# Stacking bf16 parts of keys and queries: six transfers of 16 partitions, or three of 48, 32 and 16

### Which function is being tuned?

```python
x = x + _L0_cond_ref(x, cond_1024, mask, ...)
#   scores = einsum('bhqd,bhkd->bhqk', q, k) / sqrt(16), causal, softmax, einsum with v, projection
x = x + _L1_cond_ref(cond_1024, x, W, b, alpha)
def step(h, z_t):
    gate = sigmoid(h @ Wh.T + z_t @ Wz.T + b)
    h_new = tanh(h * (1.0 - alpha) + gate * z_t)
    return (h_new, h_new)
```

### What does the change do?

The pairs are put in another order, so that pairs with the same query part are neighbours and their key parts are 0, 1, 2; 0, 1; 0. The DRAM scratch becomes window, part, column of a head, head, row. A store is three transfers (one per part) in place of one; a stack is three transfers in place of six. A run of key parts is one contiguous block of DRAM, and a run of query parts is one part read several times. The waits count accordingly.

```diff
-PAIRS = [(0, 0), (0, 1), (1, 0), (1, 1), (0, 2), (2, 0)]
+PAIRS = [(0, 0), (0, 1), (0, 2), (1, 0), (1, 1), (2, 0)]
+RUNS = [(0, 3), (3, 2), (5, 1)]
...
-        scr = {"k": dram("scr_k", [3, E, TB, B * KP], BF16), "q": dram("scr_q", [3, E, TB, B * P], BF16)}
+        scr = {"k": dram("scr_k", [QUARTERS, 3, D, H, HALF * KP], BF16),
+               "q": dram("scr_q", [QUARTERS, 3, D, H, NQ], BF16)}
...
-                width = NQ if kind == "q" else HALF * KP
-                to = scr[kind][:, m * P:(m + 1) * P, tb, hf * width:(hf + 1) * width]
+                heads = slice(m * H // EC, (m + 1) * H // EC)
                 done = f"q_stored{2 * tb + hf}" if kind == "q" else f"kq_stored{key_split(n) % 2}"
-                sp.dma_start(to.rearrange("i p n -> p i n"), parts_of(n)).then_inc(s[done], 16)
-
-            def stack(kind, tb, hf, pairs=range(len(PAIRS))):
+                for i in range(3):
+                    sp.dma_start(scr[kind][2 * tb + hf, i, :, heads].rearrange("d h n -> h d n"), parts_of(n)[:, i]
+                                 ).then_inc(s[done], 16)
+
+            def stack(kind, tb, hf):
...
-                for i in pairs:
-                    pq, pk = PAIRS[i]
-                    src = scr[kind][pk if kind == "k" else pq, :, tb, cols].rearrange("(h d) n -> d h n", d=D)
-                    to = slice(i * D, (i + 1) * D)
-                    dst = Kst[to, tb, :, cols] if kind == "k" else Qbuf[w % 3][to]
+                for first, count in RUNS:
+                    pq = PAIRS[first][0]
+                    to = slice(first * D, (first + count) * D)
+                    if kind == "k":
+                        dst, src = Kst[to, tb, :, cols], scr["k"][w, 0:count].rearrange("i d h n -> (i d) h n")
+                    else:
+                        dst = Qbuf[w % 3][to].rearrange("p h n -> p (h n)")
+                        src = scr["q"][w, pq:pq + 1].rearrange("i d h n -> i d (h n)").to_broadcast([count, D, H * NQ])
                     sp.dma_start(dst, src).then_inc(s[f"stack_{kind}{w}"], 16)
...
-                wait_once(f"stack_q{w}", 96)
+                wait_once(f"stack_q{w}", 16 * len(RUNS))
```

More of the change, by code:

```diff
@@ L315, in wait_stored @@
             if kind == "q":
-                eng.wait_ge(s[f"q_stored{2 * tb + hf}"], 16 * EC)
+                eng.wait_ge(s[f"q_stored{2 * tb + hf}"], 48 * EC)
             else:
-                eng.wait_ge(s[f"kq_stored{key_split(n) % 2}"], 16 * (key_split(n) // 2 + 1))
+                eng.wait_ge(s[f"kq_stored{key_split(n) % 2}"], 48 * (key_split(n) // 2 + 1))
         def slot_before(n):
@@ L859, in ring @@
                 wait_once("consts", CONSTS)
-                wait_once(f"stack_k{2 * qb}", 96)
-                wait_once(f"stack_k{2 * qb + 1}", 96)
-                wait_once(f"stack_q{w}", 96)
+                wait_once(f"stack_k{2 * qb}", 16 * len(RUNS))
+                wait_once(f"stack_k{2 * qb + 1}", 16 * len(RUNS))
+                wait_once(f"stack_q{w}", 16 * len(RUNS))
                 wait_once(f"ones_q{w}")
@@ L1528, in _ @@
                     first_z(m, i)
-            dve.wait_ge(s["stack_k0"], 96)
-            dve.wait_ge(s["stack_k1"], 96)
+            dve.wait_ge(s["stack_k0"], 16 * len(RUNS))
+            dve.wait_ge(s["stack_k1"], 16 * len(RUNS))
             dve.wait_ge(s["mask_stacked0"], 16)
```

### What does the profiler show before the change?

How to read it: one execution, slowest core, us unless ns; L and a number is a source line. 1 busy time by engine, 2 the same in 40 slices (tenths; PEclk the granted TensorE clock), 3 DMA queues, 4 the chain that set the end, 5 groups by cost and what they waited for, 6 DMA issues and landing times.

```text
span 534.3 us, 19772 instructions
## 1 busy us (share of the span) xinstructions
PE 450.9 (84%) x7702; PEld 342.9 (64%) x7702; DVE 329.4 (62%) x1477; ACT 212.5 (40%) x971; POOL 60.5 (11%) x111
## 2 busy tenths in 40 slices
PE   5699998998759999999999998999999976664644
PEld 3356674345547777888787877778778864543433
DVE  3368663675315666986879885655766665555553
ACT  3553663210322333225555542466654333333330
POOL 7101030100001001020100101110110020101000
PEclk9978998999865555999999998999999965555555
DMA  8776987977990010100010001001000001100002
GB/s 253 168 95 148 94 108 119 151 132 126 130 107 4 23 25 5 42 7 4 4 25 6 26 23 27 2 4 26 6 25 25 23 2 42 40 1 2 1 2 79
DMA packets 33200, 28.50 MB, mean 53 GB/s; under 512 B 8628, under 2 KB 31171, under 8 KB 33107
## 3 DMA queue, kind: packets, MB, share of 16 engines
q1 hardware_dynamic: 32915, 27.14, 29.8%
q0 software_dynamic: 192, 0.10, 0.1%
HBM read 19.22 MB, written 7.85 MB: 51 GB/s over the span
## 4 chain that ended last, share of the span: by engine, by line
PE 59%; issue 16%; DVE 10%; ACT 6%; DMA 6%; SPq 1%; POOL 1%; POOLq 0%; DVEq 0%; ACTq 0%
PE pG L1062 12%; PE pG L1042 8%; PE pV L955 6%; PE pP L885 5%; PE pS L938 4%; PE pG L1020 4%; PE pS L932 3%; PE pS L979 3%; DMA scr_q<-Qst 3%; PE pA L760 2%; DVE pA L1584 2%; PE pS L967 2%; PE pI L979 1%; DMA scr_k<-region 1%; PE pP L872 1%
## 5 line engine op out<-in xcount | busy, mean ns | idle before, releaser
L1062 PE MATMUL pG<-H,wh_parts 128*128 128x8 f16 x3060 | 129.8, 169 | 43.5 <-ACT H L1279 38.7
L1062 PEld LDWEIGHTS pG<-H,wh_parts 128*128 128x128 f16 x3060 | 115.7, 101 | 66.3 <-ACT H L1279 54.4
L1584 DVE TENSOR_TENSOR_SCAN pA<-pA,w_rec 128x32 f32<-128x32 f32 x256 | 59.1, 231 | 88.8 <-ACT pA L1274 85.6
L1274 ACT ACTIVATE pA<-pG 128x16 f32<-128x16 f32 x256 | 43.0, 168 | 168.7 <-PE pG L1062 142.7
L1578 DVE SCALAR_TENSOR_TENSOR w_rec<-Hf,leak,w_rec 128x8 f32<-128x8 f32 x512 | 97.6, 233 | 0.1
L1279 ACT ACTIVATE H<-pA 128x16 f16<-128x16 f32 x256 | 47.2, 185 | 83.3 <-DVE pA L1584 83.3
L1571 DVE TENSOR_TENSOR H<-Hf,H 128x16 f16<-128x16 f32 x255 | 47.6, 187 | 50.6 <-ACT Hf L1285 48.8
L1042 PE MATMUL pG<-wh_parts 128*128 128x256 f16 (+3 forms) x463 | 75.9, 274 | 1.0 <-issue 1.0
L675 POOL TENSOR_SCALAR w_rec<-xT 128x128 f32<-128x128 f32 x32 | 20.3, 656 | 319.4 <-ACT Hf L1285 252.0
L1231 ACT ACTIVATE region<-pS 128x512 f32<-128x512 f32 x80 | 48.3, 603 | 0.1
L1042 PEld LDWEIGHTS pG<-wh_parts 128*128 128x128 f16 x463 | 39.4, 102 | 11.0 <-issue 2.2
(11 more groups left out here) (237 smaller groups left out, 601.4 us busy)
## 6 DMA issues: line engine op xcount, KB each, us to landing
Kst<-scr_k SPq DMA_DIRECT2D x24, 258.0 KB, 10.3
scr_k<-region SPq DMA_DIRECT2D x8, 387.0 KB, 5.0
Qst<-scr_q SPq DMA_DIRECT2D x12, 256.0 KB, 13.0
att_inv<-scr_inv SPq DMA_DIRECT2D x48, 64.0 KB, 2.1
out<-region SPq DMA_DIRECT2D x8, 256.0 KB, 2.2
scr_q<-Qst SPq DMA_DIRECT2D x4, 384.0 KB, 8.4
xin<-scr_q SPq DMA_DIRECT2D x6, 256.0 KB, 8.8
xin<-in_x SPq DMA_DIRECT2D x2, 512.0 KB, 4.4
```

Source lines behind the costliest of these rows:

```text
L1062: last = pe.matmul(dst, wh_parts[:, w, k, m * P:(m + 1) * P], part[:, prev, k * B:(k + 1) * B], start=False, stop=True, skip_group_check=True)
L1584: dve.tensor_tensor_scan(arg[:, t % 2].rearrange("p a b -> p (a b)"), gate[:, t % 2].rearrange("p a b -> p (a b)"), pair.rearrange("p a b ...
```

### How fast was the old version?

| | before |
|---|---|
| device time, median of 3 runs | 531.89 us (529.35 to 548.32) |
| the profiled execution: time, span | 536.07 us, 534.3 us |
| TensorE matmul busy | 450.9 us (84%) |
| VectorE busy | 329.4 us (62%) |
| ScalarE busy | 212.5 us (40%) |
| chain that ended last, largest shares | TensorE 59%, issue 16%, VectorE 10%, ACT 6%, DMA 6% |
| the transfers on that chain | `scr_q<-Qst` 3%, `scr_k<-region` 1% |

### What did the forecast say?

Up to the recurrence's first scores the kernel was taken as bound by its transfers. A start 23 us later plus 2 us for later query stacks, on 531.9 us, gave 557 us, range 532 to 592.

### Faster or slower?

Slower: a run takes 4.5% more time than it did.

| | before | after |
|---|---|---|
| first measurement: median (lowest to highest, runs) | 531.52 us (529.35 to 548.32, 4) | 555.91 us (552.90 to 559.39, 4) |
| ratio after/before, 95% interval | | 1.0448 [1.0379, 1.0518] |
| second measurement, another chip | 546.71 us (529.81 to 559.66, 7) | 553.91 us (549.65 to 555.43, 4) |
| ratio after/before, 95% interval | | 1.021 [0.999, 1.043] |
| profiled execution of the first: time, span | 536.07 us, 534.3 us | 557.48 us, 555.7 us |

In the first measurement the change is slower; the interval of the second still includes no difference. The two differ in the kernel before, not in the changed one. Over all its 22 runs in this study the kernel before spreads from 526.6 to 559.7 us, with a median of 546.2. The ratios leave out runs that stand more than 1.5% above the fastest of their kernel, so they compare it at its best.

A forecast was written before the change was run, and what follows sets the result against it.

The forecast's parts named there:

- the confinement of the query stacks to two or three engines: Query stacks' first two transfers, repeats 3 and 2 outermost: two engines carry 528 KB of every stack.
- The assumption that a transfer is dealt to engines by its outermost dimension: All changed transfers: the outermost dimension sets the engine count, so stores use 8 engines; assumed, as no row showed it.
- The rate of 20 GB/s an engine, 27 us for the 528 KB of a stack,: Query stacks: an engine moves 20 GB/s at its fastest slice, so 528 KB take 27 us on two engines.
- a start 23 us late through the transfers: Ahead of the recurrence: two overloaded engines 17 us late, earlier stores about 5, store issues about 2, fewer stack commands return 1.
- the later query stacks "near their first use", 2 us: Inside the recurrence: later query stacks land about 27 us each, near their first use; the sum adds 2 us.
- TensorE's idle time at 145 us stays: In the recurrence: TensorE's idle time at 145 us, with the engines full, stays as in the kernel before.
- The rival, transfers spread over all engines and 524 us,: Transfers spread over all 16 engines, 16 KB rows empty the backlog at 145 to 153 us sooner: about 524 us; chance 0.11.

### Why the prediction came out at the right time with the wrong sum

Forecast were 557 us, 555.91 were measured. The direction held, and so did the confinement of the query stacks to two or three engines. Where that costs time was wrong: the forecast had nearly all of it ahead of the recurrence, the traces have it inside. Three terms of the sum were off and cancelled, and the first measurement met the kernel before mostly at its fastest; that the number is so close is luck.

**The main cause.** A query stack's first two transfers read one DRAM part three times and two times, with the repeats as outermost dimension, and so run on three and on two of 16 engines. Put back to six transfers of 16 partitions without a repeat, and with all else as changed, the kernel took 534.4 us (8 runs, 517.6 to 543.5) where the change took 554.7 (8 runs, 549.7 to 559.4; both medians over two measurements): the repeat costs 20 us. Between the first traces of the two it is 19.2 us. Lost are 15.3 from step 12 to 14, where TensorE waits 13.7 for the second window's stack, 8.2 from step 18 to 20, where denominators are queued behind the third, and 10.3 over the other steps from 14 to 34, where the change has half the clock and the other one full. Given back are 11.1 from step 6 to 8, where only the unrepeated sources leave TensorE idle, and 3.5 in smaller differences. Whether the half clock comes of the waits no run shows; in the second traces it made 4.8 us. The kernel with unrepeated sources is also 12 us under the 546.2 us of before (22 runs). In the traces nearly all of that gain is the clock from step 14 to 34 (31.2 us in place of 42.8), and no run shows that the new stores and key stacks bring it.

**What of the measured 24 us isn't the change.** The first measurement met the kernel before mostly in runs near 530 us. The trace of before taken there has TensorE at 2.4 GHz from 64 to 95 us, nearly without a break. The change, and the kernel before in another trace, have 1.2 GHz there, and that trace of before ends 10.8 us later. Between traces with the same fall, before and after are 545.2 and 555.7 us. The difference to step 255 is 10.6 us: 3.7 lost up to step 4, 9.4 given back from step 6 to 8, 4.9 more given back up to step 12 (that trace of before has a second idle stretch of 3.4 us there), 13.8 lost from step 12 to 14, 6.9 from step 18 to 20, 0.5 elsewhere. A second trace of the change ended at 551.1 us. So the change itself costs 6 to 11 us, and the rest of the 24 is the clock.

**The assumption that a transfer is dealt to engines by its outermost dimension** held for the stacks. While the first stack moves the engines' share is 0.19, three of 16, and while TensorE waits for the second it is 0.19 again. The 0.06 at 96 to 100 us is what had queued behind the first stack, which had landed by 94.0: the last key store lands at 98.7. The Trainium skill (DMA: Bandwidth & Descriptors, Rules for kernel authors) says that a leading zero-stride broadcast of c copies confines a transfer to at most c engines. This trace agrees, with 0.19 for three copies. It held for the stores of queries and keys too: by the semaphore records each of the changed ones lands in eight parts, with one more record right after it is issued, and each store of before in 16.

**The rate of 20 GB/s an engine, 27 us for the 528 KB of a stack,** was near. The first stack's rows of 16 KB move from 69.3 to 93.5 us, 24 us. The second stack is issued from 145.5 us on and the wait for it ends at 178.7, 33 us; two stacks, 1,056 KB on each of two engines, are through near 198 us, 20 GB/s.

**The step that failed first: a start 23 us late through the transfers.** It added up the engines' time as if they never idled. They did, since the second window's keys wait for TensorE: at 96 to 100 us one engine was at work. The key stack behind the first query stack is issued at 100.1 us, and at 100.2 in the trace of before with the same fall of the clock, so that query stack's 24 us on few engines cost the start nothing there. In the trace the start is 13.1 us late. But 10.6 of these are there when TensorE ends its last long projection ahead of the maxima, and they are the clock, as the chains of before, of the change and of the other trace of before show in this order (start us, us, what):

```profile
87.64 8.62 PE pS L967 x16
```

```profile
99.72 7.13 PE pS L974 x16
```

```profile
99.82 7.13 PE pS L967 x16
```

Against that other trace of before the change is 3.7 us late by step 4. So the term was sized 23 and measured about 4.

**The second: the later query stacks "near their first use", 2 us.** It was seen that they land late, but not what that costs: the wait for the second is 13.7 us. That the denominators' 8 KB would queue behind the third wasn't seen at all; measured, their store took 14.02 us, where the same store took 1.7 in before, and steps 18 to 20 took 6.9 us more. Together that is some 20 us where the sum had 2.

**The third: TensorE's idle time at 145 us stays.** It went, and gave back some 9 us, or 14 with the steps up to 12. Idle stretches of 8.2 to 10.1 us are in all five traces in which the later query stacks fill all 16 engines, and in none of the three in which they are confined. In the records of instruction transfers, the idle TensorE resumes 1.8 to 2 us behind a packet of 16 KB for the instruction queue that had been far apart from the one before: in before one lands at 130.3, the next at 151.1, TensorE resumes at 153.1; with the unrepeated sources at 139.8, 167.7 and 169.5. In the change they land at 154.6, 159.9 and 165.7. That the late instructions are the cause was not tried by a run of its own.

**The rival, transfers spread over all engines and 524 us,** was right only against the median of all runs of before: the kernel with unrepeated sources, which spreads over all engines, took 534.4 us beside 546.2 (two runs 517.6 and 521.2). Its reason was wrong: the 16 KB rows emptied the backlog of the later query stacks no sooner, 28 us from first issue to last landing as in before, and TensorE's idle stretch stayed.

### What carries over to other kernels?

Count the size of the outermost dimension on both sides of a transfer before the number of transfers: two transfers with 3 and 2 outermost made the kernel 20 us slower here than six with 16 outermost. What such a transfer holds up is seen not only at its own wait but also at the small ones behind it on the same engines, here 8 KB that took 14 us. And where a kernel's own runs spread by 5%, look at the granted clock of the stretch in two traces of the same kernel before the difference of two kernels is explained.

### What did the runs show of the hardware?

- Rows of 16 KB brought nothing for a query stack into 16 partitions on all engines. By the transfer records a row took 2.1 us there (median) and the whole moved 125 GB/s, as in before, with rows of 1 KB and the engines as full, at 121. On two or three engines the same row took 0.61 us. So the engines share a limit there that the length of the rows doesn't lift; what it is no run shows.
- Key stacks into 48 and 32 partitions did gain, at the same 1,032 bytes a row. Their source is now one contiguous block of DRAM as well, and no run tells the two apart. From 25 to 30 us the kernel before moved 115 GB/s and the change 149:

```profile
25.00:30.00 5.00, 5.00 (x38) 3.70 (x37) 2.40 (x5) 0.00 (x0) 0.00 (x0) 0.58 1.15 115
```

```profile
25.00:30.00 5.00, 4.37 (x34) 3.42 (x34) 1.92 (x5) 0.58 (x4) 0.00 (x0) 0.50 1.13 149
```

- TensorE's clock fell to 1.2 GHz between 60 and 65 us in seven of the eight traces, and it fell again in each of the long waits of the recurrence (at 148.7 us in the first trace of before, at 166.7 in that of the change). How long it stayed down then differed: with the unrepeated query sources it was back at 2.4 GHz at 172 to 175 us in both traces, and steps 14 to 34 took 31 us; in the first traces of before and of the change it was at 1.2 GHz for most of them, and they took 44 and 50. No run tells why it came back sooner.
